# Routed pairs of a mixture of experts: padded blocks per expert against dense blocks with runs

## What was changed

The pairs are sorted without padding: 2048 pairs are exactly 16 blocks, which are gathered and transposed once each. A block may hold pairs of several experts. It is visited once for each expert that it holds, as a run; there are 23 runs of (block, expert), each computing all 128 rows of its block and scattering those of its expert to their places and the others to spare rows. VectorE keeps every transposed block (`tb_all`) and copies it for each run to a ring of three (`run_copy`), at an offset that it reads into registers (`read_blocks`). Sources and destinations now come from two passes of index matmuls (`router_tokens`, `router_ids`). The routed biases stand beside each expert's weights (rows of 1156 floats instead of 1024): ScalarE and VectorE read them from the weight buffer. The shared output biases are added to the residual at once (`add_last_biases`), and the matmuls of `bias_of_blocks`, `cw_turned` and `last_biases` are gone. Of the last shared up-projection's four parts one stays in the loop instead of three.

```diff
-LAST_UP = (7, 10, 13)
+LAST_UP = (8,)
+TRING = 3
+READ_TURN = (2, 6, 10)
...
             for b in range(1, NB):
-                e = eng.value_load(e_at[0:1, b:b + 1], min_val=NS, max_val=NX - 1)
+                e = eng.value_load(e_at[0:1, b:b + 1], min_val=0, max_val=NR - 1)
...
-                after(eng, b_down, b - WRING + 1)
+                after(eng, y_ready, b - WRING + 1)
...
-            eng.wait_ge(ids_ready, 1)
+            eng.wait_ge(src_ready, 1)
             for b in range(AHEAD):
                 gather(b)
-            eng.wait_ge(ids_ready, 2)
+            eng.wait_ge(dst_ready, 1)
             for b in range(NB):
-                if b + AHEAD < NB:
+                if b + AHEAD < BLOCKS:
                     gather(b + AHEAD)
                 scatter(b)
...
+            def add_last_biases():
+
+                eng.wait_ge(b2_ready, 1)
+                eng.wait_ge(t_ready[0][1], 1)
+                eng.wait_ge(t_ready[1][1], 1)
+                eng.tensor_tensor(h2[:, :, :], h2[:, :, :],
+                                  b2_sum[:, :].rearrange("p (o d) -> p o d", o=1).to_broadcast([P, TILES, P]), ALU.add)\
+                   .then_inc(h2_biased, 1)
...
+            add_last_biases()
             choose()
             assign()
-            addresses()
-
-            def t_block_copy(b):
-
-                after(eng, b_up, b - 1)
+            runs()
+            sources()
+            pairs_of_runs()
+
+            block_of = []
+
+            def read_blocks(n):
+
+                b = len(block_of)
+                eng.wait_ge(blocks_known, 1)
+                block_of.extend(nc.values_load_multi_w_load_instructions(
+                    b_at[0:1, b:min(b + n, NB)], engines=[eng.engine], min_val=0, max_val=(BLOCKS - 1) * P)[1])
+
+            def t_block_keep(b):
+
+                after(eng, tb_copied, max(b - 1, 0))
                 eng.wait_ge(tb_turned, b + 1)
-                eng.tensor_copy(tb[:, b % 2, :], banks[7][:, 0:P]).then_inc(tb_copied, 1)
+                eng.tensor_copy(tb_all[:, b * P:(b + 1) * P], banks[7][:, 0:P]).then_inc(tb_kept, 1)
+
+            def run_copy(b):
+
+                after(eng, b_up, b - TRING + 1)
+                eng.wait_ge(tb_kept, min(b + 1, BLOCKS))
+                eng.tensor_reduce(tb[:, b % TRING, :],
+                                  tb_all[:, bass.ds(block_of[b], P)].rearrange("p (s o) -> p s o", o=1), AX.X, ALU.max)\
+                   .then_inc(tb_copied, 1)
 
             def block_out(b):
 
                 eng.wait_ge(b_down, b + 1)
-                eng.tensor_copy(y_rows[:, b, :], banks[6][:, 0:P]).then_inc(y_ready, 1)
+                eng.tensor_tensor(y_rows[:, b, :], banks[6][:, 0:P], w[:, b % WRING, B2:B1], ALU.add).then_inc(y_ready, 1)
...
             pair_weights()
+            destinations()
+            read_blocks(NB - 5 * len(READ_TURN))
             for q in range(2):
                 eng.wait_ge(t_stored[q], 16)
-            for b in range(-2, NB):
+            for b in range(2):
+                t_block_keep(b)
+                run_copy(b)
+            t_block_keep(2)
+            for b in range(NB):
+                if b in READ_TURN:
+                    read_blocks(5)
                 if b + 2 < NB:
-                    t_block_copy(b + 2)
-                if b >= 0:
-                    block_out(b)
+                    run_copy(b + 2)
+                if b + 3 < BLOCKS:
+                    t_block_keep(b + 3)
+                block_out(b)
...
             def t_block(b):
 
                 eng.wait_ge(gathered[b], 16)
-                if b == 0:
-                    eng.wait_ge(bias_copied, 1)
-                after(eng, tb_copied, b)
+                after(eng, tb_kept, b)
                 eng.transpose(banks[7][:, 0:P], t_rows[:, b, :], ident[:, :]).then_inc(tb_turned, 1)
...
             up(2, 0)
+            router_tokens()
+            for fb in (1, 2, 3):
+                up(2, fb)
+            down(1, 0)
             router_ids()
-            up(2, 1)
-            bias_of_blocks()
-            for fb in (2, 3):
-                up(2, fb)
-            for n in range(4):
+            for n in (1, 2, 3):
                 down(1, n)
 
             t_block(0)
...
             t_block(1)
             down(2, 1)
+            t_block(2)
             block_up(1)
-            t_block(2)
             down(2, 2)
             block_down(0)
             block_up(2)
...
             for b in range(2, NB):
                 if b + 1 < NB:
                     block_up(b + 1)
-                if b + 2 < NB:
+                if b + 2 < BLOCKS:
                     t_block(b + 2)
-                if b in CW_TURN:
-                    cw_turned(CW_TURN.index(b))
-                if b == BASE_TURN:
-                    last_biases(0, True).then_inc(base_done[0], 1)
                 if b in LAST_UP:
                     up(LAST, LAST_UP.index(b))
                 block_down(b)
 
-            up(LAST, FB - 1)
-            last_biases(1, False)
+            for fb in range(len(LAST_UP), FB):
+                up(LAST, fb)
+            eng.wait_ge(h2_biased, 1)
```

More of the change, by code:

```diff
@@ L39 @@
 PAIRS = TOK * TOPK
-NB = PAIRS // P + NR - 1
+BLOCKS = PAIRS // P
+NB = BLOCKS + NR - 1
 NBW = NB + 1
-WE = 2 * FF
+B2 = 2 * FF
+B1 = B2 + P
+WE = B1 + FB
 AHEAD = 9
 LAST = NS * 2 - 1
-CW_TURN, BASE_TURN = (2, 3), 5
-LAST_UP = (7, 10, 13)
+LAST_UP = (8,)
 DIAG_TURN = (4, 5, 6, 7, 8, 10, 12, 14)
 WRING = 8
-NBIAS = NR + NS
+TRING = 3
+READ_TURN = (2, 6, 10)
 OUT_PIECES = ((0, 2), (4, 6), (2, 4), (6, 8))
@@ L54, with build @@
 FAR = -3.0e38
-def build(nc, tiles, rest, experts, shared_bias, routed_b1, last_bias, gate_w, gate_b, out):
+def build(nc, tiles, rest, shared, routed, shared_b1, shared_b2, gate_w, gate_b, out):
     ctx = ExitStack()
@@ L97, in build @@
         slot_of = place("slot_of", [P, TILES * TOPK, P], BF16, 106496)
[L98 to L101, removed]
+        in_block = place("in_block", [P, TOPK * TILES, BLOCKS], BF16, 110592)
+        token_in = place("token_in", [P, TOPK * TILES, 2, BLOCKS], BF16, 111104)
+        in_run = place("in_run", [P, TOPK * TILES, NBW], BF16, 112128)
+        id_in = place("id_in", [P, TOPK * TILES, 2, NBW], BF16, 112896)
         act = place("act", [P, 2, FB * HALF], F32, 127008)
         t_cols = place("t_cols", [P, TOK], F32, 143392)
-        tb = place("tb", [P, 2, P], F32, 147488)
+        tb = place("tb", [P, TRING, P], F32, 147488)
         diag = place("diag", [P, TOPK, TILES // 2, P], F32, 149536)
+        tb_all = place("tb_all", [P, BLOCKS * P], F32, 153632)
+        passed = place("passed", [P, NBW, NR], F32, 161824)
         g = place("g", [P, 2, FF], F32, 165920)
-        t_rows = place("t_rows", [P, NB, P], F32, 170016)
-        top = [181792]
+        t_rows = place("t_rows", [P, BLOCKS, P], F32, 170016)
+        top = [178208]
         def sb(name, shape, dtype=F32):
@@ L128, in build @@
         shared_b = sb("shared_b", [P, NS * FB])
-        b1_rows = sb("b1_rows", [NR, FF])
+        b2_rows = sb("b2_rows", [P, NS, P])
+        b2_sum = sb("b2_sum", [P, P])
         gate_w_sb = sb("gate_w_sb", [P, NR])
@@ L144, in build @@
         column = sb("column", [P, P], BF16)
-        block_no = sb("block_no", [P, NBW])
-        block_at = sb("block_at", [P, NBW])
-        tri = sb("tri", [P, 2, NR, NR])
+        block_no = sb("block_no", [P, BLOCKS])
+        run_no = sb("run_no", [P, NBW])
+        run_next = sb("run_next", [P, NBW])
+        run_less = sb("run_less", [P, NBW, NR])
+        tri = sb("tri", [P, NR, NR])
         pair_id = sb("pair_id", [P, TILES * TOPK, 2], BF16)
+        token_id = sb("token_id", [P, TILES * TOPK, 2], BF16)
         dump = sb("dump", [P, NBW])
[L150 to L153, removed]
+        tri_n = sb("tri_n", [P, NR, NR])
+        starts = sb("starts", [P, NR], I32)
+        cuts = sb("cuts", [P, NR], I32)
         place_of = sb("place_of", [P, TILES, NR])
@@ L192, in build @@
         h_summed = sem("h_summed")
-        small_loaded = [sem(f"small_loaded{n}") for n in range(5)]
+        small_loaded = [sem(f"small_loaded{n}") for n in range(4)]
         const_step = sem("const_step")
@@ L225, in build @@
         slots_ready = sem("slots_ready")
+        runs_ready = sem("runs_ready")
+        b2_ready = sem("b2_ready")
+        h2_biased = sem("h2_biased")
         experts_known = sem("experts_known")
+        blocks_known = sem("blocks_known")
+        tokens_done = sem("tokens_done")
+        src_ready = sem("src_ready")
         ids_done = sem("ids_done")
-        ids_ready = sem("ids_ready")
+        dst_ready = sem("dst_ready")
         sw_loaded = [sem("sw_loaded0"), sem("sw_loaded1")]
@@ L233, in build @@
         down_done = sem("down_done")
-        gathered = [sem(f"gathered{b}") for b in range(NB)]
+        gathered = [sem(f"gathered{b}") for b in range(BLOCKS)]
         scattered = sem("scattered")
         tb_turned = sem("tb_turned")
+        tb_kept = sem("tb_kept")
```

(119 more changed lines are left out.)

66 lines of the change are left out of this document (19 added, 47 removed).

## The computation

```python
hs = gelu(einsum('td,nfd->ntf', t, sw1) + sb1[:, None, :])            # 2 shared experts, F = 512
shared = einsum('ntf,ndf->td', hs, sw2) + sb2.sum(axis=0)
probs = softmax(t @ gate_w.T + gate_b)                                # 8 routed experts
top_v, top_i = top_k(probs, 2)
cw = zeros_like(probs).at[arange(T)[:, None], top_i].add(top_v)
hr = gelu(einsum('td,efd->etf', t, rw1) + rb1[:, None, :])
oe = einsum('etf,edf->etd', hr, rw2) + rb2[:, None, :]
out = h + shared + einsum('etd,te->td', oe, cw)
```

## Baseline

| | |
|---|---|
| time, median of 3 runs | 223.8 us (221.89 to 223.87) |
| profiled execution, its own time | 224.14 us |
| its span | 222.3 us |
| TensorE matmul busy | 179.7 us (81%) |
| VectorE busy | 137.1 us (62%) |
| ScalarE busy | 58.9 us (27%) |
| GpSimd busy | 54.3 us (24%) |
| granted TensorE clock | 1.0 |
| HBM read, written | 60.51 MB, 2.56 MB |

### Profiler output for the unedited kernel

How to read it: one execution, slowest core, us unless ns; L and a number is a source line. 1 busy time by engine, 2 the same in 40 slices (tenths; PEclk the granted TensorE clock), 3 DMA queues, 4 the chain that set the end, 5 groups by cost and what they waited for, 6 DMA issues and landing times.

```text
span 222.3 us, 3166 instructions
## 1 busy us (share of the span) xinstructions
PE 179.7 (81%) x1092; PEld 107.1 (48%) x1092; DVE 137.1 (62%) x220; ACT 58.9 (27%) x153; POOL 54.3 (24%) x77
## 2 busy tenths in 40 slices
PE   0299877777777666667889979999999999999963
PEld 0023211111111111111138865658999999999762
DVE  0698888888888888888967986871122232232213
ACT  2000000000000000000027755852447667655201
POOL 6000000000000000000300300017777777777500
PEclk9999999999999999999999999999999999999999
DMA  6899999999999999999951011006999889771153
GB/s 218 314 415 426 424 426 419 421 426 419 427 421 424 424 419 424 422 424 418 398 198 48 1 47 50 0 0 198 330 310 397 246 265 321 243 232 47 49 178 108
DMA packets 13699, 63.23 MB, mean 284 GB/s; under 512 B 2427, under 2 KB 3461, under 8 KB 8941
## 3 DMA queue, kind: packets, MB, share of 16 engines
q1 hardware_dynamic: 10930, 59.23, 67.9%
q0 software_dynamic: 1472, 3.02, 4.7%
q10 hardware_dynamic: 1284, 0.82, 1.2%
HBM read 60.51 MB, written 2.56 MB: 284 GB/s over the span
## 4 chain that ended last, share of the span: by engine, by line
PE 38%; DMA 36%; DVE 13%; POOL 6%; issue 3%; ACT 1%; SPq 0%; ACTq 0%; POOLq 0%; DVEq 0%
DMA ring<-tiles_dram 30%; PE psum L829 9%; DVE ring L276 8%; PE psum L997 6%; PE psum L1008 6%; POOL y_dram L401 5%; PE psum L929 4%; PE psum L937 3%; DMA rest_tile<-rest_dram 3%; DMA y_in<-y_dram 2%; DMA y_dram<-y_rows,dst 2%; PE psum L869 2%; PE psum L863 2%; PE psum L894 1%; DVE slot_of L736 1%
## 5 line engine op out<-in xcount | busy, mean ns | idle before, releaser
L276 DVE TENSOR_TENSOR ring<-ring 128x2048 f32<-128x2048 f32 (+2 forms) x44 | 89.9, 2059 | 14.0 <-DMA ring<-tiles_dram 13.8
L829 PE MATMUL psum<-ring 128*64 128x512 f32 x312 | 77.4, 618 | 23.8 <-DVE ring L276 23.8
L829 PEld LDWEIGHTS psum<-ring 128*64 128x64 f32 x312 | 19.9, 139 | 82.0 <-DVE ring L276 55.8
L520 ACT ACTIVATE g<-psum,block_b 128x128 f32<-128x128 f32 x92 | 26.3, 368 | 23.0 <-PE psum L997 23.0
L394 POOL DMA_INDIRECT t_rows<-t_dram,src x23 | 23.7, 1032 | 27.4 <-DVE dst L768 20.7
L430 ACT ACTIVATE h_rows<-psum 128x512 f32<-128x512 f32 x1 | 0.6, 597 | 109.5 <-PE psum L829 109.5
L276 POOL TENSOR_TENSOR ring<-ring 128x512 f32<-128x512 f32 x1 | 1.7, 1726 | 104.1 <-DMA ring<-tiles_dram 104.1
L1008 PE MATMUL psum<-w,g 128*128 128x128 f32 x184 | 24.5, 276 | 0.5 <-ACT g L520 0.5
L401 POOL DMA_INDIRECT y_dram<-y_rows,dst x23 | 23.0, 1001 | 7.0 <-issue 6.1
L997 PE MATMUL psum<-tb,w 128*128 128x128 f32 x184 | 24.3, 275 | 0.0
L1008 PEld LDWEIGHTS psum<-w,g 128*128 128x128 f32 x184 | 22.6, 192 | 2.2 <-issue 1.4
(11 more groups left out here) (151 smaller groups left out, 120.7 us busy)
## 6 DMA issues: line engine op xcount, KB each, us to landing
ring<-tiles_dram SPq DMA_DIRECT2D x37, 1120.0 KB, 11.8
w<-experts_dram SPq DMA_DIRECT2D x23, 512.0 KB, 5.3
sw<-experts_dram SPq DMA_DIRECT2D x2, 512.0 KB, 12.1
ring<-tiles_dram SPq DMA_DIRECT2D x3, 256.0 KB, 10.7
ring<-tiles_dram SPq DMA_DIRECT2D x1, 608.0 KB, 10.7
ring<-tiles_dram SPq DMA_DIRECT2D x1, 512.0 KB, 11.6
t_dram<-h_rows SPq DMA_DIRECT2D x2, 256.0 KB, 2.0
y_in<-y_dram SPq DMA_DIRECT2D x2, 256.0 KB, 3.6
```

Source lines behind the costliest of these rows:

```text
L276: return eng.tensor_tensor(w, w, m, ALU.mult)
L520: n = eng.activation(g[:, b % 2, cols], banks[b % 2][:, cols], ACT.Gelu, bias=block_b1[:, fb, b:b + 1])
L829: return eng.matmul(banks[n // 2][el * B:(el + 1) * B, :], tile[0:parts, P:W0], tile[0:parts, c:c + 512], start=start, stop=stop)
```

## Forecast, written ahead of the run

TensorE's pace through the block loop was taken to decide, with new waits for VectorE: 11.4 us of waits less 5.8 saved less 0.4 gave +5.2 on 223.8, so 229.0 us, range 223.0 to 235.0.

## Measured

Slower: a run takes 5.6% more time than it did.

The changed kernel took 237.13 us (median of four executions, 234.44 to 241.47) against 223.84 us. The longest of the four, which is the profiled one (241.47 us, span 239.4 us, mean granted clock 0.957), was in a slow state and is left out of the comparisons: the other three, with clocks of 0.978 to 0.993, have a median of 236.45 us. That is 1.056 times the time before, 95% interval 1.051 to 1.061. The kernel got slower, by 12.6 us instead of the 5.2 forecast, and lies above the range. What the low clock costs is taken from the experiments.

The account below looks back on a forecast made before the run.

Parts of the forecast that it names:

- reads on VectorE put at zero: Register reads on VectorE: put at zero in the sum, with the note that reads can only add.
- The order: VectorE's loop, keep ahead of block output: TensorE waits about 0.95 us in each of turns 2 to 13, 11.4 us.
- The 0.25 us a turn for signals and refilling: Estimated part of TensorE's 0.95 us wait per turn: signals and refilling the array, 0.25 us.
- The saving on TensorE: Bias matmuls, two shared up-projections, the bias lookup and 15 transposes leave TensorE: together 5.8 us saved.
- heavier weight rows: Weight rows made larger by the change: put at zero in the sum.
- the 9.3 us of the seven gathers: Seven gathers taken off GpSimd, 9.3 us; TensorE finished only 0.4 us ahead, so its own saving decides.
- everything behind the last scatter: End of the kernel, behind the last block's rows: scatter, reload and combination, claimed unchanged.

Follow-up runs that it names:

- the repeat: The changed kernel unaltered, run again as the control on the same chip as the run with three and six unused matmuls; 236.04 us.

## Afterwards

### Why the prediction was right in direction and too low

**Main cause.** The kernel went from 223.8 to 237.1 us (236.5 without the longest execution, and the differences here are taken from that) for two reasons on VectorE, and the larger, by what leaving it out gains, is the reading of block numbers into its registers. With fixed block numbers in place of the reads and nothing else changed it took 227.4 us, 9.0 less; that is the stalls at the reads, 6.3 us, and the clock behind them, about 3. With only the order of VectorE's loop changed back (output of a block ahead of the copy of a later transposed block) it took 230.9 us, 5.6 less. With both it took 219.7 us, 3.8 less than before: without these two the dense blocks do pay, though a kernel that follows the routing needs the block numbers from somewhere.

**The step that failed: reads on VectorE put at zero.** The prediction named them, said that they could only add, and gave them no term. Each group of five reads is one load of up to 1.2 us and five register operations of 0.18 us with gaps, together 2.2 to 2.4 us in which VectorE does no work. The run copy stands behind them in VectorE's program, and TensorE's next up-projection needs it. Measured at full clock, in the run whose waits were filled with unused matmuls, the three turns with a group of reads took 4.48, 4.65 and 4.65 us from transpose to transpose instead of 2.81, together 5.3 us more, and the first group, ahead of the first block, costs 1.0 us (from the same first transpose at 153.62, the fourth came at 161.44 instead of 160.46 with the reads left out). That is 6.3 us. The Trainium skill, in "DMA: Bandwidth & Descriptors", section "Latency and other measured facts", gives a floor of about 600 ns for a `tensor_load`. The traces agree: the shortest took 624 ns, the longest 1197 ns, and the register operations come on top.

**What was not in the sum at all: the clock.** Behind the reads TensorE's granted clock fell from its higher level, 2.4 GHz, to 1.2 GHz for stretches: in the profiled execution to a mean of 0.57 over 168 to 180 us, right behind the first group of reads, where eight matmuls took 2.08 us instead of 1.16. Before, TensorE had been busy without a gap in this stage and the clock had stayed at 1.0 in the profiled execution (0.99 to 1.0 in the others). With unused matmuls in the waits the clock stayed up and the kernel took 233.6 us against 236.0 for the unaltered one beside it; with 0.6 us that these matmuls cost by themselves, the clock is worth about 3 us in a typical execution. In the longest execution, where the clock (0.957) fell behind all three groups in the loop, it was about 8 (the last block ended 7.8 us later). The order alone does not lower it: with the reads left out the eleven waits for the output remained, and the clock was 1.0. With the order changed back and the reads left in, TensorE stood 2.31, 2.48 and 2.49 us at the three groups, and the clock fell behind the second alone. In all these traces the clock fell in this stage only behind a read; why behind one wait and not behind another as long stays open. The Trainium skill, in "TensorE: Matmul & The Clock Gate", part 1, section "What's actually happening", says that the throttled state is the default and that activity releases it. The runs agree with it: filling the waits with work was enough to hold the clock.

**The order: right, size nearly right.** The prediction had TensorE waiting in turns 2 to 13 for transpose, copy and output, 12 x 0.95 = 11.4 us. With the reads out of the way a turn took 2.81 us against 1.90 of work: 0.91 us, in eleven turns, 10.0 us together. The twelfth is the one in which a shared up-projection fills the wait. The 0.25 us a turn for signals and refilling was an estimate from no row; 0.65 of the 0.91 us is idle time and 0.26 us is lost beyond it. Undoing the order gains less, 5.6 us, or 7.7 with the reads out, because the run's copy is one copy more than before: with the old order and no reads a turn takes 2.17 us, not 1.90.

**The saving on TensorE: right in total.** 5.8 us were forecast. With both costs out the last block ended 2.4 us earlier than before (205.3 against 207.7), although eleven turns still carried 0.28 us each for that second copy, 3.1 us: 5.5 us saved. With the reads alone left out, 10.0 - 5.5 = +4.5 us were to be expected at the last block, and +4.4 were found. The parts of the saving were not measured one by one. The heavier weight rows, put at zero like the reads, have little room in this, and none of TensorE's waits between the blocks is put down to a weight load.

**GpSimd and the end.** That the 9.3 us of the seven gathers would not count was right: GpSimd waited 36.5 us for outputs. That everything behind the last scatter would be unchanged was wrong by 2 us in the kernel's favour: the reading back was issued 2.3 us behind the start of the last scatter instead of 4.3. Before, the last scatters were issued every 1.3 us, as fast as GpSimd could, and after every 1.8 us, at the blocks' pace; that a backlog of scatters made the difference was not tested.

**Sum.** On the traces: waits 10.0, reads 6.3, savings -5.5, end -2.1, and the clock about 3 in a typical execution: +11.7 us. The span of the repeat's trace is 11.6 us above that of the kernel before (233.9 against 222.3). By the medians the difference is 12.5 us for the repeat and 12.6 for the first set; executions of the kernel before alone lie between 221.9 and 225.2 us. Against the forecast of +5.2, the reads and the clock are the 9 us that were missing, and the shorter end took back 2.

### What to carry to other kernels

A read of a value into a compute engine's register costs that engine its place in the pipeline, here 2.2 to 2.4 us for five; if other engines wait for its next instruction, price the read as a stall, and give it a term in the sum before it is shown harmless. Where a change turns TensorE from an engine that never waited into one that waits, ask what its clock will do: the stalls at the reads cost 6 us here and the clock behind them another 3, while shorter waits of 0.65 us in eleven turns left the clock at 1.0. In a loop of two engines that run each program strictly in order, write down for each wait which instruction the releaser must pass first; that rule forecast the order's 0.91 us a turn.

### What the runs showed of the hardware that was not expected

The granted clock differed from one execution to the next of the same kernel (0.957 to 0.993, 241.5 to 234.4 us), while the same kernel with its waits filled scattered little (233.48 to 233.84 us). Not all scatter is the clock's: two executions of the kernel before, both at a clock of 1.0, took 222.0 and 223.9 us. A copy at an offset held in a register took 0.282 us, at a fixed offset 0.278 and 0.283 us. Using the register is cheap but not free: a register operation of 0.046 us stands ahead of each such copy (the row below, from the changed kernel), and with the order changed back, where this copy stands on TensorE's path, a turn took 2.27 us with registers and 2.17 without.

```profile
L822 DVEq FUSED_REGOPS  x23: 46/46/52, 155.2 to 221.9; - x23
```
